# First-layer weight rounding split between VectorE and GpSimd, with the preparation of layer 1 put in another order

**Profiler page.** How to read it: one execution, slowest core, us unless ns; L and a number is a source line. 1 busy time by engine, 2 the same in 40 slices (tenths; PEclk the granted TensorE clock), 3 DMA queues, 4 the chain that set the end, 5 groups by cost and what they waited for, 6 DMA issues and landing times.

```text
span 142.1 us, 2079 instructions; the slowest of 8 cores (139.8 to 142.1 us)
## 1 busy us (share of the span) xinstructions
PE 124.8 (88%) x747; PEld 70.6 (50%) x747; DVE 112.4 (79%) x243; ACT 85.7 (60%) x151; POOL 48.9 (34%) x37
## 2 busy tenths in 40 slices
PE   1000899999999999999999999999999999999992
PEld 1000579544444543344444434444444478888881
DVE  0089989995698864989989999969999899206971
ACT  4003869089999798689246008689999786900000
POOL 5009994299999900000000003000000000099900
PEclk9999999999999999999999999999999999999999
DMA  3999999999999862000001930000000000000573
GB/s 102 214 337 304 330 333 342 337 324 355 317 336 346 325 212 104 0 0 0 0 5 25 193 77 2 0 0 5 0 0 0 0 0 5 0 0 37 184 247 126
DMA packets 9563, 19.62 MB, mean 138 GB/s; under 512 B 4785, under 2 KB 5809, under 8 KB 8658
## 3 DMA queue, kind: packets, MB, share of 16 engines
q1 hardware_dynamic: 9554, 19.50, 43.2%
HBM read 16.35 MB, written 2.10 MB: 130 GB/s over the span
## 4 chain that ended last, share of the span: by engine, by line
PE 80%; DVE 13%; DMA 4%; issue 1%; ACT 0%
PE ph L961 39%; PE ph L974 10%; PE po L974 10%; PE ph L988 9%; PE po L988 6%; DMA consts_chain<-chain_first_rows 4%; DVE bn L532 3%; PE ps L1067 3%; PE ps L988 2%; DVE consts_chain L574 2%; DVE xs L580 2%; DVE xt_parts L585 1%; DVE wsum L611 1%; DVE mv L537 1%; DVE inv_b L544 0%
## 5 line engine op out<-in xcount | busy, mean ns | idle before, releaser
L961 PE MATMUL ph<-xt_parts,w_q 128*128 128x512 f16 x256 | 55.9, 379 | 0.2 <-DVE w_q L626 0.2
L961 PEld LDWEIGHTS ph<-xt_parts,w_q 128*128 128x128 f16 x256 | 24.9, 98 | 30.2 <-DVE xt_parts L585 0.5
L361 POOL TENSOR_SCALAR w_q<-w_raw,inv_gamma 128x512 int16<-128x512 f32 x10 | 22.7, 2281 | 4.4 <-DVE inv_gamma L597 4.4
L929 PE MATMUL ps<-ident 128*128 128x256 f16 x49 | 8.7, 333 | 12.0 <-DVE consts_chain L574 11.9
L371 POOL TENSOR_TENSOR x_rest<-x_rest,b_all 128x512 f32<-128x512 f32 x4 | 4.9, 1268 | 36.0 <-ACT b_all L513 36.0
L637 DVE TENSOR_TENSOR h_parts<-h,h_parts 128x512 f16<-128x512 f32 x16 | 12.1, 763 | 6.5 <-ACT h L438 6.5
L974 PE MATMUL ph<-w_q,h_parts 128*128 128x512 f16 x64 | 16.4, 379 | 0.0
L974 PE MATMUL po<-w_q,h_parts 128*128 128x512 f16 x64 | 16.4, 379 | 0.0
L357 POOL TENSOR_SCALAR w_q<-w_raw 128x512 f16<-128x512 f32 x6 | 12.2, 2055 | 8.1 <-DMA w_raw<-w 8.1
L434 ACT ACTIVATE h_parts<-ph,b_s 128x512 f16<-128x512 f32 x16 | 11.7, 730 | 5.4 <-PE ph L961 5.4
L366 POOL TENSOR_TENSOR b_sum<-b_sum,conv_t 128x512 f32<-128x512 f32 x1 | 1.3, 1277 | 36.7 <-DVE b_sum L654 36.7
(11 more groups left out here) (117 smaller groups left out, 212.1 us busy)
## 6 DMA issues: line engine op xcount, KB each, us to landing
w_raw<-w SPq DMA_DIRECT2D x9, 512.0 KB, 13.0
w_raw<-conv_w SPq DMA_DIRECT2D x4, 1024.0 KB, 13.4
w_raw<-w SPq DMA_DIRECT2D x3, 1024.0 KB, 19.9
xs<-memory_rows SPq DMA_DIRECT2D x2, 512.0 KB, 20.4
x_rest<-x_rows SPq DMA_DIRECT2D x2, 512.0 KB, 22.6
out_rows<-consts_chain SPq DMA_DIRECT2D x4, 256.0 KB, 2.5
consts_chain<-chain_rest_rows SPq DMA_DIRECT2D x1, 768.0 KB, 8.1
out_rows<-x_rest SPq DMA_DIRECT2D x3, 256.0 KB, 2.9
```

Source lines behind the costliest of these rows:

```text
L361: nc.gpsimd.tensor_scalar(w1_whole[:, c, :], w1_raw[:, c, :], inv_gamma[:, 0, 1:2], 1.0, ALU.mult, ALU.min).then_inc(w1_signs_made, 1)
L929: nc.tensor.matmul(ps[1][:, 0:2 * P], warm[:, 0:P], warm[:, :], start=True, stop=True)
L961: last = nc.tensor.matmul(z_bank(g, c)[:, :], w1_q[:, c, k * P:(k + 1) * P], part[:, k, :], start=(k == 0 and part is xt_hi), stop=(k == C ...
```

**Timings so far.**

| | before |
|---|---|
| time, median of 3 runs | 144.9 us (144.14 to 145.32) |
| the profiled execution | 144.16 us, span 142.1 us on its slowest core |
| spans of the 8 cores | 139.8 to 142.1 us |
| granted TensorE clock, every core | 1.00 |
| TensorE busy | 124.8 us, 88% |
| VectorE busy | 112.4 us, 79% |
| ScalarE busy | 85.7 us, 60% |
| GpSimd busy | 48.9 us, 34% |
| the chain that ended last | PE 80%, DVE 13%, DMA 4% |

**Reference program.**

```python
def _quantize(W):
    gamma = jnp.mean(jnp.abs(W))
    return jnp.clip(jnp.round(W / (gamma + EPS)), -1.0, 1.0)

# x1: x plus a memory: rows of layernorm(x) shifted by 77 places or 18, the raw context, and
# a strided convolution (rate 4, conv_w 4 x 512 x 512) of 72 of the normalised rows
x = x + xattn(ctx, layernorm(x), conv_w, conv_b)
h = relu(layernorm(x) @ quantize(W1).T + b1)
x = x + h @ quantize(W2).T + b2
```

**Modification.**

- GpSimd signs only chunks 0 and 1. Of the others it rounds 4, 6, 8, 10 and 12 to 15; VectorE rounds 2, 3, 5, 7, 9 and 11 itself, from float32 to int16, and finishes them in the next instruction.
- ScalarE takes the root of group 0's second variance after three sums of w1 and not after four. TensorE turns the four tiles in a row, and adds up w1's sums 3 to 8 behind them.
- VectorE makes all four tiles' low parts ahead of its two sums of w1. It splits the part of b1 over the cap (`split_over`) behind chunk 8 of layer 1, and not ahead of the second row load's statistics.
- The convolution's loads stand ahead of the loads of memory rows and x rows of group 1, and wait for VectorE's and GpSimd's rounding.

```diff
-W1_SIGNS = 6
+W1_SIGNS = 2
+W1_POOL = (4, 6, 8, 10, 12, 13, 14, 15)
+OVER_AT = 8
-WARM_TURN = 3
-W1_EARLY_SUMS = 4
-W1_TURN_SUMS = (None, 4, 5, None)
-W1_LAST_SUMS = (6, 7, 8)
-W1_LAST_WARM = (8, 1, 0)
+W1_EARLY_SUMS = 3
+W1_LAST_SUMS = (3, 4, 5, 7, 6, 8)
+W1_LAST_WARM = (2, 2, 6, 4, 2, 1)
...
             sp.dma_start(b2_sum[0:1, :], b2).then_inc(b2_loaded, DMA)
+            for k in range(CD):
+
+                if k == 0:
+                    sp.wait_ge(total_ready, 1)
+                    sp.wait_ge(w1_signs_made, W1_SIGNS)
+                by_pool = len([c for c in W1_POOL if c < (k + 1) * RATE])
+                sp.wait_ge(w1_dve_rounded, (k + 1) * RATE - W1_SIGNS - by_pool)
+                if by_pool > 0:
+                    sp.wait_ge(w1_pool_rounded, by_pool)
+                sp.dma_start(conv_wt[:, k * RATE:(k + 1) * RATE, :].rearrange("p r d -> p (r d)"), conv_w[k]).then_inc(
+                    conv_w_loaded[k], DMA)
             for j in range(HALVES):
                 load_memory(j)
             for j in range(HALVES):
                 load_x(j)
-            for k in range(CD):
-
-                if k == 0:
-                    sp.wait_ge(total_ready, 1)
-                sp.wait_ge(w1_signs_made, (k + 1) * RATE)
-                sp.dma_start(conv_wt[:, k * RATE:(k + 1) * RATE, :].rearrange("p r d -> p (r d)"), conv_w[k]).then_inc(
-                    conv_w_loaded[k], DMA)
...
-                        continue
-                    pool.wait_ge(inv_gamma_ready[0], 1)
-                    nc.gpsimd.tensor_scalar(w1_whole[:, c, :], w1_raw[:, c, :], inv_gamma[:, 0, 1:2], 1.0, ALU.mult,
-                                            ALU.min).then_inc(w1_signs_made, 1)
+                    elif c in W1_POOL:
+                        pool.wait_ge(inv_gamma_ready[0], 1)
+                        nc.gpsimd.tensor_scalar(w1_whole[:, c, :], w1_raw[:, c, :], inv_gamma[:, 0, 1:2], 1.0, ALU.mult,
+                                                ALU.min).then_inc(w1_pool_rounded, 1)
...
-            for j in range(4):
+            for j in range(3):
                 abs_sum_w1(j)
             root(1, 0, T, 2 * T)
-            for j in range(4, 6):
+            for j in range(3, 5):
                 abs_sum_w1(j)
-            for t in range(T // 2):
+            for t in range(T):
                 first_parts(t, ph[t])
-            abs_sum_w1(6)
-            for t in range(T // 2, T):
-                first_parts(t, ph[t])
+            for j in range(5, 7):
+                abs_sum_w1(j)
...
             def quantise_w1(c, part=slice(0, D)):
 
+                if c >= W1_SIGNS:
+                    if c in W1_POOL:
+                        dve.wait_ge(w1_pool_rounded, W1_POOL.index(c) + 1)
+                    else:
+                        dve.wait_ge(w1_loaded[[f <= c < f + n for f, n in zip(W1_FIRST, W1_PARTS)].index(True)], DMA)
+                        w1_done[0] += 1
+                        nc.vector.tensor_scalar(w1_whole[:, c, :], w1_raw[:, c, :], inv_gamma[:, 0, 1:2], 1.0, ALU.mult,
+                                                ALU.min).then_inc(w1_dve_rounded, 1)
+                        dve.wait_ge(w1_dve_rounded, w1_done[0])
+                    return nc.vector.tensor_scalar(w1_q[:, c, :], w1_whole[:, c, :], -1.0, SIGN_SIZE, ALU.max, ALU.mult)
                 dve.wait_ge(w1_signs_made, c + 1)
-                if c >= W1_SIGNS:
-                    return nc.vector.tensor_scalar(w1_q[:, c, :], w1_whole[:, c, :], -1.0, SIGN_SIZE, ALU.max, ALU.mult)
...
-            split_over()
             dve.wait_ge(chain_loaded[1], DMA)
...
-            for t in range(T // 2):
+            for t in range(T):
                 second_parts(t, ph[t])
             for j in DVE_PARTS[0]:
                 abs_sum_w1(j)
-            for t in range(T // 2, T):
-                second_parts(t, ph[t])
...
                 hidden_first_rest(c)
+                if c == OVER_AT:
+                    split_over()
...
-            for t, j in enumerate(W1_TURN_SUMS):
+            for t in range(T):
                 turn(t, ph[t])
-                warm_up(WARM_TURN)
-                if j is not None:
-                    w1_threshold(j)
```

More of the change, by code:

```diff
@@ L229, in xattn_ffn_program @@
         w2_parts_added = sem("w2_parts_added")
+        w1_pool_rounded = sem("w1_pool_rounded")
+        w1_dve_rounded = sem("w1_dve_rounded")
         total_ready = sem("total_ready")
@@ L598, in invert_w1 @@
                     inv_gamma_ready[0], 1)
+                dve.wait_ge(inv_gamma_ready[0], 1)
             def invert_w2():
@@ L618, in abs_sum_w2 @@
                     "p c d -> p (c d)"), AX.X, ALU.add, apply_absolute_value=True).then_inc(dve_abs_summed[1], 1)
+            w1_done = [0]
             def quantise_w1(c, part=slice(0, D)):
+                if c >= W1_SIGNS:
[8 more added lines that the diff above has]
+                    return nc.vector.tensor_scalar(w1_q[:, c, :], w1_whole[:, c, :], -1.0, SIGN_SIZE, ALU.max, ALU.mult)
                 dve.wait_ge(w1_signs_made, c + 1)
-                if c >= W1_SIGNS:
-                    return nc.vector.tensor_scalar(w1_q[:, c, :], w1_whole[:, c, :], -1.0, SIGN_SIZE, ALU.max, ALU.mult)
                 sizes = w1_sizes[:, c * D:(c + 1) * D]
```

**Effect.** Change in run time: +1.7%.

The changed kernel took 146.78 us (median of 6 runs, 146.21 to 147.31), the kernel before 145.11 us beside it. The ratio is 1.0171, with a 95% interval of 1.0126 to 1.0216: slower by about 1.7%, outside the forecast range. All ratios in this document compare fast executions only and are not the quotients of the medians, which are over all executions; that quotient is 1.0115 here. The profiled execution took 146.21 us; its spans are 140.2 to 144.4 us, and the granted TensorE clock was 1.00 on every core.

A forecast was written before the change was run, and what follows sets the result against it. It took VectorE's chain up to 26.4 us, then TensorE, as the bound; 0.5 us won in front less a 0.2 us stall gave 0.3 us off, so 144.6 us, range 143.7 to 145.4 us.

The forecast's parts named there:

- The late rows: Group 1's rows, queued behind the convolution's loads from about 46 us, land near 58 us; VectorE wants them at 57.
- The slack: VectorE's slack in group 1 should take up the 1 to 2 us by which late rows delay it.
- The front: Ahead of layer 1: statistics 0.98 us earlier without b1's split, less some 0.4 us, leaves 0.5 us.
- VectorE's wait for w1's total: Ahead of layer 1: w1's total comes behind VectorE's last sum; the trip through TensorE costs some 0.4 us.
- The stall for w2's sum: Within layer 1: VectorE's own rounding delays w2's sum, so TensorE stalls about 0.2 us.
- The sum without the late rows: Whole kernel: 0.5 us won in front less 0.2 us stall, 0.3 us off.
- The other side: Rounding and late rows hold up VectorE; TensorE waits 1.5 us or more; 145.8 us. Slower by over 1%: chance 0.08.

**Why the prediction was wrong.**

The forecast was 144.6 us, within 1%; the kernel took 146.78 us, 1.7% slower. The cause is the order of the loads. The convolution's four loads, each with a wait for rounded chunks of w1, were put ahead of the rows of group 1 in one in-order queue. The rows landed at 61.4 us on the slowest core, VectorE was ready for them at 56.1 us, and TensorE ran dry behind it for w2's third chunk (1.6 us) and for group 1's turned rows (1.5 us). With the rows loaded first and all else of the change kept, the kernel took 143.87 us, 0.9964 of the kernel before (0.9917 to 1.0011); with the order alone put into the kernel before it took 149.04 us, 1.0318.

Step by step:

- **The late rows: right mechanism, wrong size, and this was the step that failed.** I said that they would be issued from about 46 us, land near 58 us, where VectorE would want them at 57, and that its slack would take up this delay of 1 to 2 us. They were issued from 44.1 to 47.0 us, but on the slowest core they landed at 61.4 us, and VectorE, with the shorter front, was ready at 56.1 us: it waited 5.3 us. I had taken 5.0 us for one of the convolution's loads alone, and about 7 us for the four loads of rows. But the third and fourth of the convolution's loads were released nearly together, at 43.2 to 43.7 us, so that 4 MB had to land from there. The DMA engines of that core were 57% busy from 44 to 48 us, and then, fully busy, moved 262 to 277 GB/s from 48 to 56 us, where the slowest core of the kernel before had 320 to 363 GB/s while it loaded from 36 to 48 us. On the four cores where the third load was issued first, at 42.0 to 42.5 us, the engines moved 387 to 422 GB/s from 44 to 48 us; there the rows landed at 57.2 to 58.5 us, about as forecast, and VectorE was ready at 55.0 to 55.5 us. On the other four it was issued at 42.9 to 43.9 us, they moved 137 to 227 GB/s, and the rows landed at 60.5 to 61.4 us. Why the rates differ, no run settled.
- **The slack: about 1.9 us, which was right.** I had counted on it to take up 1 to 2 us. The eight cores of the changed kernel waited 2.1 to 5.3 us for the rows. Their time from the start of layer 1 to the end is 116.5 us where the wait was 2.1 us, 117.2 where it was 3.0, 118.8 where it was 4.5, and 119.6 where it was 5.3. With the rows first it is 116.2 us in the middle of the cores. So a wait costs itself less 1.9 us: 5.3 less 1.9 is 3.4, and 119.6 less 116.2 is 3.4. With the order alone changed the core that waited longest, 7.6 us, took 121.4 us against 115.7 us before, which is 5.7 more, and again 1.9 us less than the wait; a core of the same run that waited 6.0 us, with the TensorE clock at 1.00 throughout, lost 4.0 us. That both kernels fall on one line, with and without VectorE's rounding, is why the rounding has no part in these 3.4 us.
- **The front: 0.5 us forecast, 0 to 0.5 us got.** Taking the split of b1 out does free 1 us on VectorE, and the profiled core took 18.5 us from its first statistics to layer 1 and not 19.6. VectorE's wait for w1's total, 0.4 us by my estimate, took 0.55 us there. The median of the eight cores moved only from 19.7 to 19.2 us, and with the rows loaded between the convolution's second and third load, and the same front, it stayed at 19.7 us. I had read the landing of the second row load on one core (9.3 us) and taken it for all. On others it lands about when the split used to end, and with the split gone they wait: 1.7 us on the slowest core of the run with the rows first. The split had been filling a wait. The slowest core sets the time, so a late load there takes the gain of the others away.
- **What shortened the front besides: GpSimd's silence.** I had put no term on it. VectorE's four normalisations took 2.5 to 2.8 us beside GpSimd's signing in the kernel before and 1.92 us in the changed one, where GpSimd had stopped. With the reordering alone and GpSimd signing six chunks the front had no gain in the middle of the cores (19.7 us), and the kernel took 143.62 us, 0.9995 of before. With the wait for the second row load taken off, that front is 19.4 us, and 18.7 to 19.1 us where GpSimd had stopped. That the rest is GpSimd's doing is likely but was not isolated, as these kernels differ in the rounding as a whole.
- **The stall for w2's sum: 0.2 us forecast, 0.5 us got.** My own terms did not give 0.2 us: a slack of 0.92 us less 0.5, against 0.7 to 1.2 us more work, leaves a stall of 0.3 to 0.8 us, and the measured one lies in that. From the start of layer 1 to the convolution TensorE took 28.8 us, and 28.3 us before. Its weight loads waited 0.6 us for VectorE's sum over w2. The run with the old rounding and the split in its new place took 28.3 us, so the rounding does it and not the split.
- **The sum without the late rows** is then at most 0.5 us won in front and 0.5 us lost in layer 1, about nothing, where I had 0.3 us. The run with the rows first, at 0.9917 to 1.0011 of before, agrees with either.
- **The other side** that I gave held the right event, late rows and TensorE waiting for group 1's parts, at 145.8 us, though TensorE's wait of 1.6 us was for w2's third chunk and not for w2's sum; I gave too little weight to it and too little time.

**What to carry to other kernels.**

In these kernels a load that waited for a semaphore held up all that was queued behind it in the same queue, whatever they needed: loads that were issued from 17.9 us came at 44.1 us, behind waits that were none of theirs. When loads are reordered, work out for each one behind the wait: the time at which the last wait ahead of it ends, plus all bytes released from there, against the time at which its reader is ready. Read a landing that a sum rests on from all cores and not from one: an engine's small work ahead of a load may be filling a wait, and what takes it out then wins only where the load is early.

**What the runs showed of the hardware.**

- VectorE's tensor_scalar from float32 to float32, 128x512, took 2.48 to 2.95 us for four while GpSimd ran its own over other data, on every core of the kernel before and of the one with the reordering alone, and 1.91 or 1.92 us on every core of the changed kernel and of the one with the rows first, where GpSimd had signed two chunks and stopped. By the Trainium skill, "SBUF — State Buffer", section "SBUF: two separate sides", VectorE and GpSimd share one pair of ports under an exclusive lock: a GpSimd instruction, or a VectorE one that uses two ports or has two inputs in SBUF, takes it for the whole instruction and blocks the other. The trace agrees only in that the operations beside GpSimd are longer. GpSimd's own took 2.1 us each without a gap from 14.65 to 23.03 us, and all four of VectorE's passed in 2.49 us meanwhile, so none of them was held up for a whole one. Slowest core of the kernel before:

```profile
14.65 8.38 POOL L357 TENSOR_SCALAR w_q<-w_raw 128x512 f16<-128x512 f32 x4
```

```profile
19.97 2.49 DVE L580 TENSOR_SCALAR xs<-consts_chain,mv,inv 128x512 f32<-128x512 f32 x4
```

- DMA engines that are fully busy do not always move the same: a share of 1.02 to 1.04 came with 262 to 277 GB/s from 48 to 56 us in the changed kernel, and 1.00 to 1.07 with 320 to 363 GB/s from 36 to 48 us before, each on the slowest core. On core 2 of the changed kernel it was 422 GB/s, at a share of 1.03, from 44 to 48 us.
- The first row load landed at 4.3 to 6.8 us in the eight cores of one execution of the kernel before, and the spans nearly follow it: 139.8 us on a core with 4.3 us, 142.1 us on the core with 6.8 us.
- TensorE's granted clock can fall behind a wait of a few microseconds: with the order of the loads alone changed it was 0.50 from 66 to 68 us on a core whose TensorE had waited 3.8 us until 64.96 us, and stayed at 1.00 on a core of the same execution where it had waited 2.2 us.
